# Wide squares summed by GpSimd, and four more one-hots on ScalarE, in the product-key stage of a vision tower

**Profile.** How to read it: one execution, slowest core, us unless ns; L and a number is a source line. 1 busy time by engine, 2 the same in 40 slices (tenths; PEclk the granted TensorE clock), 3 DMA queues, 4 the chain that set the end, 5 groups by cost and what they waited for, 6 DMA issues and landing times.

```text
span 3302.2 us, 86440 instructions
## 1 busy us (share of the span) xinstructions
PE 2173.1 (66%) x25239; PEld 1670.2 (51%) x25239; DVE 2461.2 (75%) x17813; ACT 1685.7 (51%) x4784; POOL 1699.0 (51%) x4143
## 2 busy tenths in 40 slices
PE   9997888677898166663556665566566655665664
PEld 3443677566787145542444444444454444444453
DVE  0001888668122177775999999999999999999997
ACT  0001333221232155552677677777777677777774
POOL 0001444323776466663555565665555666655654
PEclk9998766697899566665656666666656666666655
DMA  8772222221343111110000000000000000000000
GB/s 341 304 290 98 71 69 68 64 73 55 100 89 67 21 31 37 34 34 14 6 7 9 8 7 7 7 7 7 7 9 7 8 7 7 7 7 7 9 8 8
DMA packets 166743, 166.40 MB, mean 50 GB/s; under 512 B 42728, under 2 KB 151890, under 8 KB 162572
## 3 DMA queue, kind: packets, MB, share of 16 engines
q1 hardware_dynamic: 147124, 147.86, 13.5%
q0 software_dynamic: 16480, 15.76, 2.6%
q10 hardware_dynamic: 3064, 1.86, 0.2%
HBM read 130.21 MB, written 35.18 MB: 50 GB/s over the span
## 4 chain that ended last, share of the span: by engine, by line
DVE 32%; PE 14%; ACT 5%; issue 3%; POOL 0%; DVEq 0%; ACTq 0%; POOLq 0%
PE pr_ps L1559 6%; DVE pr_si L1800 6%; DVE pr_sw L1790 6%; DVE pr_oh_lo L1849 5%; DVE pr_sv L1795 4%; PE pr_ps L1511 3%; PE pr_ps L1568 3%; ACT pr_qs L1622 3%; DVE pr_w_hi L1853 2%; DVE pr_si L1786 2%; DVE pr_sv L1779 1%; DVE pr_oh_hi L1847 1%; DVE pr_cw L1813 1%; DVE pr_w L1851 1%; PE pr_ps L1512 1%
## 5 line engine op out<-in xcount | busy, mean ns | idle before, releaser
L1559 PE MATMUL pr_ps<-pr_w_hi,pr_oh_lo 128*32 128x8 f16 x16640 | 268.9, 205 | 288.6 <-DVE pr_o L1866 271.5
L1559 PEld LDWEIGHTS pr_ps<-pr_w_hi,pr_oh_lo 128*32 128x32 f16 x16640 | 264.4, 158 | 299.8 <-DVE pr_w_hi L1853 287.5
L1681 ACT ACTIVATE pr_apart<-pr_lo,pr_minus 128x256 f16<-128x256 uint16 x780 | 317.3, 496 | 0.0
L1518 PE MATMUL pr_ps<-of_ident,pr_q 128*128 128x128 f32 x260 | 72.2, 432 | 350.6 <-ACT pr_q L1631 350.6
L148 PE MATMUL em_ps<-em_x,em_w 128*128 128x512 f32 x576 | 254.5, 600 | 6.9 <-DMA em_x<-in_x_main 6.9
L1526 PE MATMUL pr_ps<-pr_kblk,pr_qT 128*128 128x256 f32 x520 | 223.7, 604 | 29.5 <-ACT pr_qT L1637 29.5
L1518 PEld LDWEIGHTS pr_ps<-of_ident,pr_q 128*128 128x128 f32 x260 | 46.4, 216 | 375.3 <-issue 344.0
L186 DVE SCALAR_TENSOR_TENSOR em_tokT<-em_ps,em_bias,em_pos 128x512 f32<-128x512 f32 x16 | 12.0, 751 | 260.2 <-PE em_ps L137 251.9
L1800 DVE FIND_INDEX8 pr_si<-pr_sv,pr_sw 128x8 uint32<-128x64 f32 x1040 | 203.4, 218 | 0.0
L1786 DVE FIND_INDEX8 pr_si<-pr_sv,pr_s 128x8 uint32<-128x64 f32 x1040 | 203.4, 218 | 0.0
L1790 DVE MATCH_REPLACE8 pr_sw<-pr_sv,pr_s 128x64 f32<-128x64 f32 x1040 | 202.6, 206 | 0.0
(11 more groups left out here) (328 smaller groups left out, 7355.1 us busy)
## 6 DMA issues: line engine op xcount, KB each, us to landing
em_x<-in_x_main SPq DMA_DIRECT2D x16, 2560.0 KB, 13.7
em_x<-in_x_main SPq DMA_DIRECT2D x16, 1536.0 KB, 7.0
mx_w_e<-in_w_ffn SPq DMA_DIRECT2D x16, 578.0 KB, 4.0
a_x<-h SPq DMA_DIRECT2D x64, 130.0 KB
a_xr<-h SPq DMA_DIRECT2D x64, 130.0 KB
h<-a_h SPq DMA_DIRECT2D x64, 130.0 KB
em_x<-in_x_main SPq DMA_DIRECT2D x16, 512.0 KB, 3.7
h<-em_tok POOLq DMA_DIRECT2D x16, 260.0 KB, 10.0
```

What stands on the lines that cost most here:

```text
L1559: last = nc.tensor.matmul(ps_w[g * 32:(g + 1) * 32, u * HI * SPLIT:(u + 1) * HI * SPLIT], oh_lo[:, :, c], w_hi[:, :, :, c].rearrange("p a ...
L1681: last = nc.scalar.activation(apart[:, e - e0, :], lo[:, :], ACT.Abs, bias=minus[:, e:e + 1])
```

**Timings so far.**

| What | Value |
|---|---|
| Median of 3 runs | 3299.89 us (3293.38 to 3303.80) |
| Profiled execution | 3303.81 us, span 3302.2 us |
| Busy, whole span | PE 66%, DVE 75%, ACT 51%, POOL 51% |
| Busy in 2000 to 2400 us | DVE 390.60 us, ACT 286.28 us, PE 242.78 us, POOL 236.77 us |
| Granted TensorE clock in 2000 to 2400 us | 0.61 |
| VectorE's 20 low one-hots of one tile (L1849) | 2.79 us |
| Wait of VectorE for the expert numbers (L1839) | 0.41 and 0.32 us in two tiles |

**Reference program.**

```python
def _L1_ffn_ref(hidden_states, Wq, bq, ln_g, ln_b, keys0, keys1, expert_down, expert_up):
    H, QD, K, PK = (8, 64, 16, 64)
    q = (hidden_states @ Wq.T + bq).reshape(b, s, H, QD)
    mu = jnp.mean(q, axis=-1, keepdims=True)
    var = jnp.mean((q - mu) ** 2, axis=-1, keepdims=True)
    q = (q - mu) / jnp.sqrt(var + 1e-05) * ln_g + ln_b
    s0 = jnp.einsum('bshq,eq->bshe', _l2norm(q0), _l2norm(keys0))   # q0, q1: halves of q
    s1 = jnp.einsum('bshq,eq->bshe', _l2norm(q1), _l2norm(keys1))
    sc0, ix0 = jax.lax.top_k(s0, K)
    sc1, ix1 = jax.lax.top_k(s1, K)
    ...   # the 16 best sums of the pairs: fs, and fi = ix0 + ix1
    w = jax.nn.softmax(fs, axis=-1)
    inner = jnp.einsum('bsd,bshkd->bshk', hidden_states, expert_down[fi])
    act = jax.nn.gelu(inner, approximate=False)
    out = jnp.einsum('bshk,bshko->bso', act * w, expert_up[fi])
```

**Change tried.** The squares of the 512 query elements become one activation without a sum. GpSimd adds each head's 64 squares in halves, with six additions that wait for each other. ScalarE's Ln and Exp of the variance become a function of their own, which waits for that sum and stands after the copy of the expert numbers (`move_i`). ScalarE makes 16 of the low one-hots in place of 12, and VectorE 16 in place of 20.

```diff
-    BY_ACT = (20, 32)
+    BY_ACT = (16, 32)
...
+                def sum_q(t):
+                    pool.wait_ge(S["q_sq"], t + 1)
+                    st = Steps(pool, S["h_half"], 5 * t)
+                    part = qs[:, :].rearrange("p (h c) -> p h c", h=H)
+                    for n in (32, 16, 8, 4, 2):
+                        st.link(nc.gpsimd.tensor_tensor(part[:, :, 0:n], part[:, :, 0:n], part[:, :, n:2 * n], ALU.add))
+                    nc.gpsimd.tensor_tensor(hvar[:, :], part[:, :, 0], part[:, :, 1], ALU.add).then_inc(S["q_sum"], 1)
+
                 def root_q(t):
                     refine(t, 1, S["q_rough"], hrstd[:, :], hln[:, :], hvar[:, :], 1.0 / QD, EPS, S["q_rstd"])
...
                     if has(i, 1):
+                        sum_q(i + 1)
                         root_q(i + 1)
...
                 def squares(t):
                     a.wait_ge(S["q_mm"], t + 1)
-                    for h in range(H):
-                        last = nc.scalar.activation(qs[:, h * QD:(h + 1) * QD], ps_q[:, h * QD:(h + 1) * QD], ACT.Square,
-                                                    accum_out=hvar[:, h:h + 1])
-                    last.then_inc(S["q_sq"], 1)
-                    a.wait_ge(S["q_sq"], t + 1)
+                    after(a, S["q_sum"], t)
+                    nc.scalar.activation(qs[:, :], ps_q, ACT.Square).then_inc(S["q_sq"], 1)
+
+                def root_q(t):
+                    a.wait_ge(S["q_sum"], t + 1)
                     rsqrt(hrstd[:, :], hln[:, :], hvar[:, :], 1, t, eps[:, 0:1], 1.0 / QD).then_inc(S["q_rough"], 1)
...
                     if has(i, -1):
                         move_i(i - 1)
                     if has(i, 1):
+                        root_q(i + 1)
+                    if has(i, 1):
                         scale_q(i + 1)
                         move_q(i + 1)
```

**Predicted.** The prediction took the loop through TensorE, ScalarE and GpSimd to bound the changed kernel: 14.9, 4.3, 5.1 and 5.2 us make 29.5 us a tile, 3.0 more. Over 65 tiles that is 195 us: 3495 us, range 3450 to 3535.

**After the run.** The edit cost 5.8% of the run time.

The changed kernel takes 3488.95 us (median of 5 runs, 3487.85 to 3494.70) against 3299.60 us for the kernel before in the same five rounds: 1.0576 times, 95% interval 1.0562 to 1.0590. That is 189 us more. The prediction said 3495 us, in a range from 3450 to 3535.

What follows compares the result with a forecast made beforehand.

Steps and rivals of the forecast that it cites:

- What set the pace before: Last stage of the kernel before: VectorE, busy 390.6 of 400 us, sets the pace of 26.52 us a tile.
- Wider share of ScalarE: ScalarE's low one-hots in the last stage: four more Abs add 1.63 us, a Relu a third wider 0.92 us.
- Squares to scaled queries: From start of squares to scaling: 5.2 us instead of 3.76, from 0.55 activation, 2.5 additions with handoffs, 2.0 roots.
- The sum over the loop: Last stage, scatter to scatter: 14.9, 4.3, 5.1 and 5.2 us give 29.5 us a tile; 195 us over 65 tiles.
- The expert numbers for VectorE: VectorE's wait for the expert numbers: they come about 1.1 us earlier, perhaps removing 0.3 to 0.4 us.
- What VectorE saves: VectorE in the last stage: four of twenty low one-hots go, 0.56 us a tile, and perhaps its expert-number wait.
- The other way that the prediction named: Additions and wider Relu hide in slack, VectorE stays the limit and saves 0.9 us a tile: 3240 us; faster 0.05.

**Why the prediction of a slower kernel was right.**

**The cause.** The change lengthens a loop of waits, and what it takes off VectorE brings nothing. In one turn of the loop the scatter on TensorE is followed by the next tile's queries, their squares, the scaled queries, ScalarE's low one-hots, and the next scatter. ScalarE's part used to end 1.21 us before the scatter started, and VectorE set the pace, at 26.52 us a tile. Even when nothing else is waited for, 0.09 us pass between the two, so 1.12 us could be used up. The change adds 1.60 us between the start of the squares and the scaled queries and 2.46 us between these and the end of the Relu, 4.06 us in all. Now the scatter waits for ScalarE, 4.6 us after VectorE is done, and a tile takes 29.46 us; 2.94 us over 64 periods are 188 of the 189 us.

**In the changed kernel both halves lie in that loop.** With sixteen one-hots on ScalarE alone the kernel took 3356.6 us, 57 more than before, and the scatter waited for the Relu in every tile. With five of the six additions left out of the changed kernel it took 3354.6 us, 134 less than the 3489.0 of the changed kernel. The same six additions, put where GpSimd idles and into a tile that nobody reads, changed nothing (3354.7 against 3356.6 us). And 1.2 us a tile of more work for ScalarE, in the gap where it waits for a transpose, left the changed kernel at 3483.9 us. So it is neither the load of GpSimd nor that of ScalarE, but the length of this loop.

**The wide squares alone cost time in another way.** With the wide squares and the GpSimd sum alone the kernel took 3379.1 us, 79 more than before, where the loop would give 31. There VectorE never waits for the scatter and still sets the pace; its own busy time grew from 25.8 to 26.9 us a tile, because it and GpSimd hold each other up. The two halves taken alone therefore cost 79 and 57 us, and these numbers are not two shares of the 189.

**What set the pace before: nearly right.** The prediction named VectorE, busy 390.6 us of 400. In 1000 us it also waited 10.8 us, in 29 of 38 tiles, for the expert numbers, whose copy comes after the squares on ScalarE (us in total, times, longest):

```profile
DVE pr_lo L1839 <- ACT pr_fi L1657: 10.8, 29, 0.4
```

Its pace was thus already tied, in those tiles, to the scatter, the queries and the squares.

**Wider share of ScalarE: right.** The prediction put 1.63 us for four more Abs and 0.92 us for a Relu a third wider. Measured, the Abs went from 4.88 to 6.47 us and the Relu from 2.76 to 3.62: 1.59 and 0.86 us.

**Squares to scaled queries: right, with a small miss.** Forecast were 5.2 us in place of 3.76, with 0.55 for the wide square, 2.5 for the additions and 2.0 for the roots. Measured were 5.36: 0.60 for the square, 2.74 from its end to the end of the additions, 2.02 from there to the scaling. One activation of 512 elements does in 0.60 us what eight with a running sum did in 1.75, but the sum it leaves out costs more than it saves.

**The sum over the loop: right.** Forecast were 29.5 us a tile and 195 us in all, measured 29.46 and 189; 64 periods lie between 65 tiles, and the prediction counted 65. Small misses cancel in the sum: squares to scaling took 0.16 us more than forecast, and the scatter with its start 4.21 us in place of 4.3.

**The expert numbers for VectorE: mis-sized.** The prediction said that they would come about 1.1 us earlier against the squares. Their copy begins 2412.41 - 2411.56 = 0.85 us after the squares begin; before it was 2326.52 - 2323.94 = 2.58, so it is 1.7 us. VectorE's wait for them is gone. It did not matter, since VectorE then waits 2.1 us for the scatter.

**What VectorE saves: wrong, without effect on the time.** The prediction took 0.56 us of one-hots off each of VectorE's tiles. With sixteen one-hots on ScalarE alone VectorE is indeed busy 25.4 us a tile in place of 25.8 (916.15 us in 36 tiles against 929.65 in 36). In the changed kernel it is busy 25.9 us (855.04 in 33). So the saving is gone. The other way that the prediction named, 3240 us by 0.9 us a tile that come off whole, was not there to be had: of the 0.9 us only the wait for the expert numbers went.

**Not foreseen.** What eats the saving is that GpSimd and VectorE now meet. GpSimd's first candidate addition took 2.94 us in about one tile in three and not 0.41, and in other tiles VectorE's own one-hots took longer. The prediction took the durations of both engines as fixed. In the changed kernel this lies outside the loop that sets the pace, as the scatter waits 4.6 us longer for ScalarE than for VectorE in the tile that was taken apart. The Trainium skill, page "SBUF — State Buffer", section "SBUF: two separate sides", describes the port pair that the two engines share as an exclusive lock in which one engine is fully blocked while the other runs. The trace agrees with being blocked: that addition begins at 2422.36 and ends at 2425.30, just after VectorE's sixteen low one-hots end at 2425.01.

**What to carry to other kernels.**

Before work is moved off the busiest engine, look for the loop of waits that comes next and how much it has to spare; here it was 1.21 us, which the end of ScalarE's Relu and the start of the scatter show in the timeline. An engine's busy share says little about that: ScalarE stood at 286 us of 400 and had all but no room where it counted. A reduction split into small steps that wait for each other should be placed where nobody waits for it, or left with the instruction that sums as it goes, even if that looks slow. Busy shares of two kernels with different periods are compared per tile: VectorE's share fell from 391 to 355 us of 400, and its work for a tile did not fall at all. And work added to GpSimd can lengthen VectorE's own instructions, so their durations are not fixed terms of a sum.

**What the runs showed of the hardware.**

- **VectorE and GpSimd can hold each other up.** In the changed kernel GpSimd's first addition of the candidates (128 elements) fell, in 14 of 47 tiles from 1600 to 3000 us, into VectorE's comparisons on 16-bit data. Timeline of such a tile and, below, of one in which GpSimd came first:

```profile
2422.24 0.61 DVE L1858 TENSOR_SCALAR pr_oh_hi<-pr_hi 128x256 f16<-128x256 uint16 x4
2422.36 2.94 POOL L1344 TENSOR_TENSOR pr_cand<-pr_svs 128x128 f32<-128x128 f32 x1
2422.77 2.24 DVE L1860 TENSOR_SCALAR pr_oh_lo<-pr_lo 128x256 f16<-128x256 uint16 x16
```

```profile
2392.78 1.01 DVE L1858 TENSOR_SCALAR pr_oh_hi<-pr_hi 128x256 f16<-128x256 uint16 x4
2392.97 0.42 POOL L1344 TENSOR_TENSOR pr_cand<-pr_svs 128x128 f32<-128x128 f32 x1
...
2393.71 2.68 DVE L1860 TENSOR_SCALAR pr_oh_lo<-pr_lo 128x256 f16<-128x256 uint16 x16
```

  In the first GpSimd stands still through nearly all twenty comparisons, not one of them only. In the second VectorE is held up instead: 1.01 us for the four high comparisons, not 0.61, and 2.68 for the low ones, not 2.24. In the kernel before, that addition never took over 0.42 us in 38 tiles from 2000 to 3000 us.
- **TensorE's granted clock differed between the runs.** In the window from 2000 to 2400 us it was 0.61 before, 0.59 after, 0.69 with sixteen one-hots on ScalarE alone, and 0.50, the lower level of 1.2 GHz throughout, with five additions left out. The scatter of 256 small matmuls took 4.12 us in every one of them. The wide query matmuls took 2.07 us before and 1.67 us in the run at 0.69, and ScalarE's mean wait for the queries was 2.50 and 1.99 us. The cause of the different clocks was not tried.
